# A decoder layer on one core: the share of the next batch's scan that is woven into the attentions, 0.6 to 1.0

**Profiler page.** One profiled execution on the slowest core, in us unless ns is written; L12 is line 12 of the kernel. 1 busy time (PEld: TensorE's weight loads), 2 busy tenths in 40 slices (PEclk: granted clock), 3 DMA queues, 4 the chain that ended last, 5 costly groups with the idle time before them and its releaser, 6 DMA issues.

```text
span 3924.6 us, 55141 instructions
## 1 busy us (share of the span) xinstructions
PE 3484.9 (89%) x22721; PEld 2583.2 (66%) x22721; DVE 2053.8 (52%) x3898; ACT 1327.7 (34%) x1854; POOL 750.1 (19%) x601
## 2 busy tenths in 40 slices
PE   4678988899997888899999788899999888789999
PEld 3555554489885455468988455447898745448998
DVE  4564456556554455655655446555565443444444
ACT  1123333433322333343332333343332243343332
POOL 0021110122222121012223120102222211002332
PEclk9788798999998899989999889989999987889999
DMA  2011111111112111001111211100111211201111
GB/s 63 0 38 38 45 37 25 33 30 41 41 45 66 34 49 45 26 22 41 41 41 56 63 40 32 49 22 30 42 41 37 66 51 45 53 22 38 46 49 38
DMA packets 116764, 159.27 MB, mean 41 GB/s; under 512 B 18820, under 2 KB 87574, under 8 KB 116502
## 3 DMA queue, kind: packets, MB, share of 16 engines
q1 hardware_dynamic: 116514, 155.75, 13.8%
HBM read 131.69 MB, written 24.01 MB: 40 GB/s over the span
## 4 chain that ended last, share of the span: by engine, by line
PE 74%; DVE 12%; issue 3%; ACT 3%; POOL 1%; SPq 1%; DMA 0%; DVEq 0%; ACTq 0%; POOLq 0%
PE PS L1215 18%; PE PS L1201 18%; PE PS L869 7%; DVE mx L1714 6%; PE PS L1110 5%; PE PS L1131 5%; PE PS L1078 3%; PE PS L1159 2%; PE PS L1147 2%; PE PS L1139 2%; PE PS L989 2%; PE PS L951 1%; PE PS L975 1%; ACT qs L1325 1%; PE PS L1093 1%
## 5 line engine op out<-in xcount | busy, mean ns | idle before, releaser
L1215 PEld LDWEIGHTS PS<-w,mid 128*128 128x128 f32 x6144 | 803.6, 191 | 41.2
L1215 PE MATMUL PS<-w,mid 128*128 128x256 f32 x6144 | 815.5, 283 | 0.0
L1379 ACT ACTIVATE va_or_context_and_gl<-PS,eb 128x512 f32<-128x512 f32 x512 | 352.6, 689 | 1000.0 <-PE PS L1201 983.4
L1337 ACT ACTIVATE pt<-PS 128x1024 f32<-128x1024 f32 (+4 forms) x512 | 422.2, 862 | 538.1 <-PE PS L1110 268.8
L1859 DVE CAST mid<-va_or_context_and_gl 128x512 fp32r<-128x512 f32 x512 | 231.1, 451 | 637.0 <-ACT va_or_context_and_gl L1379 632.8
L1714 DVE TENSOR_REDUCE mx<-PS 128x4 f32<-128x616 f32 (+5 forms) x480 | 445.3, 958 | 122.7 <-PE PS L1082 81.2
L1110 PE MATMUL PS<-qs,keys 99*128 99x512 bf16 (+4 forms) x1024 | 307.8, 389 | 145.2 <-DVE mx L1714 82.4
L1861 DVE TENSOR_TENSOR mid<-va_or_context_and_gl,mid 128x512 fp32r<-128x512 f32 x512 | 375.1, 733 | 17.6
L1078 PE MATMUL PS<-keys,qs 96*128 96x154 bf16 (+4 forms) x1280 | 273.3, 328 | 73.8 <-DVE mx L1714 32.3
L1960 POOL TENSOR_TENSOR w<-piece,w 128x512 fp32r<-128x512 f32 x128 | 216.7, 1694 | 541.3 <-ACT w L1371 541.3
L1110 PEld LDWEIGHTS PS<-qs,keys 99*128 99x128 bf16 (+1 forms) x1024 | 102.0, 112 | 282.7 <-DVE mx L1714 124.7
(11 more groups left out here) (231 smaller groups left out, 5149.6 us busy)
## 6 DMA issues: line engine op xcount, KB each, us to landing
piece<-in_L_ffn_e_w SPq DMA_DIRECT2D x256, 256.0 KB, 2.6
keys<-k_store SPq DMA_DIRECT2D x48, 192.0 KB, 3.3
xq_store<-parts SPq DMA_DIRECT2D x16, 384.0 KB, 2.7
qs<-xq_store SPq DMA_DIRECT2D x32, 192.0 KB, 3.4
k_store<-parts SPq DMA_DIRECT2D x16, 384.0 KB, 2.5
q_store<-parts SPq DMA_DIRECT2D x16, 384.0 KB, 2.6
keys<-k_store SPq DMA_DIRECT2D x48, 128.0 KB, 3.1
qs<-q_store SPq DMA_DIRECT2D x32, 192.0 KB, 3.4
```

The costliest lines, as they stand in the source:

```text
L1215: m = nc.tensor.matmul(pair(use)[:, t * D:(t + 1) * D], mid[:, n % (LAG + 1), a, t * P:(t + 1) * P], w2[:, f, bb, :], start=(f == 0 and t ...
L1337: nc.scalar.activation(pt[0:ksz, index % 4, :, a:QW], pair(use).rearrange("p (j k) -> p j k", j=2)[0:ksz, :, a:QW], ACT.Exp, scale=SCALE). ...
L1379: nc.scalar.activation(gl[:, n % 2, :], PS[:, 6 + n % 2, :], ACT.Gelu, bias=eb1[:, e, f:f + 1]).then_inc(gelu_made, 1)
```

**Old kernel.**

| what | before |
|---|---|
| median of 3 runs | 3908.64 us |
| profiled execution, its span | 3925.92 us, 3924.6 us |
| PE (TensorE matmul) busy | 3484.9 us (89%) |
| DVE (VectorE) busy | 2053.8 us (52%) |
| ACT (ScalarE) busy | 1327.7 us (34%) |
| POOL (GpSimd) busy | 750.1 us (19%) |
| DMA | 159.27 MB, mean 41 GB/s |
| chain that ended last | PE 74%, DVE 12%, issue 3%, ACT 3% |

**Task.**

```python
x = x + scan(_layernorm(x))            # per token t: h = a_t * a_base * h + b_t x_t ; y_t = h . c_t
x = x + cross(_layernorm(x), ctx)      # 16 heads of 16, 154 keys
x = x + block(_layernorm(x))           # causal self attention, 16 heads of 16, 1024 keys, then:
    kmask = logits >= top2(logits)[..., -1:]
    w = softmax(where(kmask, logits, -inf))
    mid = gelu(einsum('bsd,edf->bsef', h2, e_w1) + e_b1)          # all 8 experts, 256 -> 1024
    eo = einsum('bsef,efd->bsed', mid, e_w2) + e_b2               # 1024 -> 256
    moe = einsum('bse,bsed->bsd', w, eo)
```

**Patch.** One constant of the planner. The attentions credit the scan's track with `SHARE` of its length, the mixture with the rest; at 1.0 the mixture's steps credit it with nothing, so that a mixture step that is ready goes ahead of any scan step that is left. No instruction is added or removed by hand; their order on the engines changes.

```diff
-SCAN_LENGTH, ATTENTION_LENGTH, MIXTURE_LENGTH, SHARE = 235.0, 677.0, 306.0, 0.6
+SCAN_LENGTH, ATTENTION_LENGTH, MIXTURE_LENGTH, SHARE = 235.0, 677.0, 306.0, 1.0
```

**Estimate beforehand.** TensorE was taken to bound the kernel, with idle gaps in the attentions. Attentions pay 60 us, mixtures give back 41: 19 us per batch, 57 for three, a third off, about 40 us slower: 3948 us, range 3898 to 4005 us.

**After the run.** The kernel now needs 1.5% more time.

| | before | after |
|---|---|---|
| median | 3908.76 us (3906.27 to 3914.7, 4 runs) | 3967.7 us (3961.05 to 3989.32, 4 runs) |
| span of the profiled execution | 3924.6 us | 3968.9 us |
| PE busy | 3484.9 us (89%) | 3497.8 us (88%) |
| DVE busy | 2053.8 us (52%) | 2020.2 us (51%) |

The ratio is 1.0149, 95% interval 1.0124 to 1.0174: 59 us slower. The two profiles lie 44 us apart (the profiled execution of before was a longer one), so the profiles are used for where the time went, the medians for how much.

What follows compares the result with a forecast made beforehand.

Steps and rivals of the forecast that it cites:

- The gaps are not filled: Attentions: the scan's part there has not filled TensorE's gaps; it costs 90 us of span for 86 us of PE time.
- What the mixture gives back: Mixture: moving the other 0.4 of the scan out gives back about 440 - 399 = 41 us per batch.
- What the attentions pay: Attentions: the moved part costs 60 us per batch at the first part's rate, 90 * 0.4 / 0.6.
- The direction: Whole kernel: slower by over 0.2%, chance 0.72; about 40 us slower in all.
- the forecast's own rule: Per batch: the attentions pay at the first part's rate, less what the mixture gives back; 19 us more.
- its strongest rival: Attentions: second part fills gaps, costs only 30 us each; three batches win 33 us, 3876 us; faster by over 0.2%: 0.18.
- A third off: Attentions: higher clock and scan steps in row-maxima waits save a third of 57 us, leaving about 40 us.

**Why the prediction was right, and which of its terms were off.**

The kernel was forecast to become slower, by about 40 us, to 3948 us; it became 59 us slower, 3967.7 us. That the scan's steps do not fill the attentions' gaps was right. That the move loses time by it was luck: it followed from two terms that were both mis-sized, and with these read rightly the same rule gives a faster kernel.

**The main cause.** The change takes some 290 of the scan's matmuls per batch out of the mixture and puts them into the attentions, where they cost more. In batch 2 the mixture gives back 54 us (439 to 385): 51.5 us of TensorE's busy time and 2.5 us of idle. The attentions pay 71 us (505 to 576): 58.4 us of longer busy time and 12.6 us of more idle. So the loss is mostly new idle: over the whole span TensorE is busy for 13 us longer and idle for 31 us longer. Among its waits in the attentions of batch 2, those for the row maxima (38.5 to 27.4 us) became shorter, those for an eviction of the scan's own that holds a shared PSUM slot (1.2 to 11.4 us) and for the attentions' exponentials (6.1 to 13.6 us) longer. Whether another slot would remove the new idle was not tried.

**The gaps are not filled, right.** The forecast took from the trace of before that the scan's first part had left the idle of the attentions as it was (77 of 500 us with it, 74 of 410 us without), and that the second would cost its time, too. It did: with 39.5 us of the scan's projections left out in batch 2, the attentions of the kernel after became 40 us shorter, and their idle stayed, 93 after 94 us. In batch 1 they became 36 us shorter; in batch 0 the mixture started only 14 us earlier, at a lower granted clock in part of the stretch. For the scan's other matmuls it was not tried. That the idle would grow, from 81 to 94 us, was no term of the forecast.

The Trainium skill, page "Perfetto Trace Analysis", section "Optimization Strategy", says that interleaving stretches with different limits may improve performance. Here that holds in part: with the whole scan beside the mixture the kernel took 3982.17 us, with the part that the planner places by readiness beside the attentions 3908.76 us, with all of it there 3967.7 us.

**What the mixture gives back, mis-sized.** It was put at 41 us, the difference between a mixture with its part of the scan (440 us) and that of the last batch (399 us). The joins that the last batch lacks and the final store were said to cancel roughly. But the 399 us were counted from a round time, 3525 us, and the last mixture's first matmul starts at 3542.3 us: 17 us of them belong to the attentions. From its first to its last matmul that mixture takes 376 us, and one that has its joins and no scan 385 us. So 54 us came back, not 41.

**What the attentions pay, mis-sized.** It was put at 60 us: 90 us for the first part (500 less 410), times 0.4 / 0.6. The same round limit had made the attentions of batch 3 too short, 410 instead of 425 us, so the first part cost 505 - 425 = 80 us by this comparison, and 77 us against the attentions of batch 2 with no scan beside them (428 us). And it was 75 of the planner's 116 steps of a scan, 0.65 and not 0.6. At that rate the rest would pay 42 to 44 us. It paid 71 us.

**The direction, luck.** 60 - 41 = 19 us per batch was forecast before any discount, and 71 - 54 = 17 us came. With the stretches cut at their matmuls, the forecast's own rule gives 42 to 44 us paid and 54 us back: some 30 us faster for three batches, near 3876 us, the time that it gave its strongest rival. What kept it on the slower side was a limit 17 us too early; what made the kernel slower was that the second part cost far more than the first, which it did not foresee.

**A third off, wrong.** From the 57 us of three batches the forecast took a third off, because the granted clock might rise again, as it had from 0.83 to 0.89 with the first part, and because a scan step can stand in the waits for the row maxima. Neither gave anything: the attentions' granted clock was 0.88 before and 0.88 after, a mean of times at 2.4 and at 1.2 GHz, and of the wait of weight loads for the maxima (32.9 us) 12 us did go, but TensorE's idle as a whole grew. Without the discount the forecast would have been 3966 us, nearer, by the same luck.

**Why a step moved costs more than the steps already there.** The first part came with a gain: beside it the granted clock of the attentions was 0.88 instead of 0.83, and their own matmuls, added up by group, took 418 us instead of 438 us, while the idle went only from 79.4 to 81.4 us. The second part found no such gain, 422 us at 0.88, and brought 12.6 us of idle. Why it brought it is not shown. By the planner's rule the steps that were there already are those for which no attention step was ready: with the share at 0.3 as many of them (75) lie ahead of the mixture as at 0.6, and the kernel took 3916.33 us beside 3910.43 us of the kernel before on the same chip. A share that binds puts scan steps ahead of attention steps that are ready. With the share at 0.75, about half the dose, nearly the whole loss was there, 3970.4 us beside 3914.93 us, with 91 us of idle in the attentions. That fits, but no run kept the number of steps and changed only their places.

**How much of it is DVE, not settled.** With most of the scan's DVE elements left out (67 us less of DVE work in the attentions of the kernel after), that kernel took 3916.52 us, and the kernel before with the same cut 3871.19 us. So the move still cost 45 us, where it had cost 59: DVE's part is about a third by the medians, and with their intervals anything from nothing to some two thirds. In batch 2 of the profiles the cut left 4 us of the 17 us per batch; most of the remaining difference lies in batch 0, at different granted clocks.

The Trainium skill, "Perfetto Trace Analysis", section "Identifying the Most-Contended Engine", calls matmul busy time a bad measure of how near TensorE is to its limit and wants the kernel's share of the peak arithmetic rate and the share of weight loads instead. By the share of weight loads the attentions had room: 249 of 505 us (49%), against 386 of 439 us (88%) in the mixture. The trace agrees that the mixture is the fuller of the two; but room by that measure is not room for more work in this order, as the 40 us for 39.5 us of matmuls show.

**What to carry to other kernels.**

Where a first part of other work has left an engine's idle time as it was, do not count on the second part to fill it: in this kernel the idle even grew. Price the second part at its full engine time in its new place, do not carry over the rate of the first, which may hold a gain that comes only once (here the granted clock, 0.83 to 0.88), and compare with what the old place gives back. To size that giving-back, use a stage that has everything but the moved work, and cut stages at their own first and last matmul, not at round times: 17 us at one limit decided the direction of this forecast. And where an order is made by readiness, look first whether the knob binds at all: here 0.3 and 0.6 took the same time, and at 0.75 nearly the whole price was there.

**What was not expected.**

- Both extremes lose about the same: the whole scan beside the mixture 3982.17 us (the kernel before on that chip 3914.93 us), the whole beside the attentions 3967.7 us (3908.76 us). Beside the mixture the first part costs 94 us, beside the attentions 77 us, though the mixture has next to no idle in either case (5.8 and 8.3 us).
- Half the dose cost nearly as much as the whole: 3970.4 us beside 3914.93 us, and 3967.7 us beside 3908.76 us.
- With 67 us less of DVE work, the same matmuls of the attentions of batch 2 were busy for 466.5 instead of 482.0 us, at a granted clock of 0.91 instead of 0.88. In the kernel before, the same cut left the clock near where it was, 0.89 after 0.88, and the busy time too, 422.2 after 423.6 us. Whether DVE's work did it is not shown: the attentions of batch 3, with the same instructions in every kernel, were busy for 346.0 us at 0.83 in the kernel after, for 341.1 us at 0.85 with the share at 0.75, and for 331.9 us at 0.87 with the projections cut.
